# Products that nobody reads, on TensorE at the entry of three stages of a graph network kernel

**Trace summary.** How to read it: one execution, slowest core, us unless ns; L and a number is a source line. 1 busy time by engine, 2 the same in 40 slices (tenths; PEclk the granted TensorE clock), 3 DMA queues, 4 the chain that set the end, 5 groups by cost and what they waited for, 6 DMA issues and landing times. The chain is left out here.

```text
span 1231.0 us, 15627 instructions
## 1 busy us (share of the span) xinstructions
PE 1044.1 (85%) x4756; PEld 800.4 (65%) x4756; DVE 779.0 (63%) x1804; ACT 544.8 (44%) x914; POOL 798.3 (65%) x767
## 2 busy tenths in 40 slices
PE   4799888946489999995899989999799888498885
PEld 2587667735368888871577767777577666376663
DVE  7766666557466666623677745655577665288885
ACT  2455555622144444431344524444354343376663
POOL 5368888746777757437865644543666783488884
PEclk9799999988599999995899989999899999799998
DMA  8522222120343453216654322222434575456692
GB/s 264 178 65 76 62 67 77 43 64 1 76 70 103 98 170 102 77 54 210 191 164 137 116 76 87 88 85 87 120 110 154 189 242 178 147 169 198 207 318 95
DMA packets 91702, 154.28 MB, mean 125 GB/s; under 512 B 36562, under 2 KB 36812, under 8 KB 91370
## 3 DMA queue, kind: packets, MB, share of 16 engines
q0 software_dynamic: 37200, 79.00, 21.9%
q1 hardware_dynamic: 53056, 71.79, 17.4%
q10 hardware_dynamic: 1364, 2.50, 0.7%
HBM read 102.07 MB, written 67.95 MB: 138 GB/s over the span
## 5 line engine op out<-in xcount | busy, mean ns | idle before, releaser
L190 PE MATMUL n_mm<-w_dense_hi,n_hi 128*128 128x512 f32 (+1 forms) x236 | 105.0, 445 | 15.4 <-DVE n_h L1693 13.0
L190 PE MATMUL n_mm<-w_slot_hi,n_hi 128*128 128x512 f32 (+1 forms) x276 | 115.5, 418 | 0.0
L1575 POOL DMA_INDIRECT out<-n_s,node_of x39 | 40.0, 1026 | 115.4 <-ACT n_s L1644 58.7
L190 PE MATMUL n_mm<-w_slot_lo,n_hi 128*128 128x512 f32 (+1 forms) x276 | 109.5, 397 | 0.0
L190 PE MATMUL n_mm<-w_slot_hi,n_lo 128*128 128x512 f32 (+1 forms) x276 | 109.1, 395 | 0.0
L330 ACT ACTIVATE waste<-key_row,key_col 125x2500 bf16<-125x2500 f32 x40 | 94.7, 2369 | 5.7 <-PEq L160 5.7
L190 PE MATMUL n_mm<-w_dense_lo,n_hi 128*128 128x512 f32 (+1 forms) x236 | 94.8, 402 | 0.0
L190 PE MATMUL n_mm<-w_dense_hi,n_lo 128*128 128x512 f32 (+1 forms) x236 | 94.6, 401 | 0.0
L297 POOL DMA_INDIRECT order<-node_i,place_i x79 | 78.9, 998 | 24.1 <-issue 24.1
L1569 POOL TENSOR_TENSOR n_xs<-n_xs,half_c 128x512 f32<-128x512 f32 (+1 forms) x59 | 76.5, 1298 | 1.5 <-DMA n_xs<-in_x,node_of 0.2
L190 PEld LDWEIGHTS n_mm<-w_dense_hi,n_hi 128*128 128x128 f32 (+1 forms) x236 | 45.5, 193 | 42.7 <-issue 33.0
(11 more groups left out here) (377 smaller groups left out, 3292.6 us busy)
## 6 DMA issues: line engine op xcount, KB each, us to landing
neigh<-res SPq DMA_DIRECT2D x60, 256.0 KB, 3.1
x_src<-x SPq DMA_DIRECT2D x20, 256.0 KB, 2.0
z_rows<-z SPq DMA_DIRECT2D x20, 256.0 KB, 2.7
z_rows<-res SPq DMA_DIRECT2D x20, 256.0 KB, 2.1
n_xs<-x_src SPq DMA_DIRECT2D x20, 256.0 KB, 3.1
x_mid<-n_x SPq DMA_DIRECT2D x19, 256.0 KB, 2.7
m_mid<-n_h SPq DMA_DIRECT2D x19, 256.0 KB
n_xs<-x_mid SPq DMA_DIRECT2D x19, 256.0 KB, 3.0
```

The costliest lines, as they stand in the source:

```text
L190: last = nc.tensor.matmul(bank[0:m, :], a[:, k, 0:m], b[:, k, :], start=(n == 0), stop=(n == 3 * KC - 1))
L1575: self.pool.indirect_dma_start(out, bass.IndirectOffsetOnAxis(ap=node_of[0:m, c:c + 1], axis=0), s2[c % NS][0:m, :], None, bounds_check=se ...
```

**Old kernel.**

- median of 3 runs: 1232.94 us
- the profiled execution's own time: 1232.74 us
- its span: 1231.0 us
- TensorE matmul (PE) busy: 1044.1 us, 85%
- TensorE weight load (PEld) busy: 800.4 us, 65%
- VectorE (DVE) busy: 779.0 us, 63%
- GpSimd (POOL) busy: 798.3 us, 65%
- ScalarE (ACT) busy: 544.8 us, 44%

**Task.**

```python
# N = 10000 nodes, E = 2500 edges (src, dst; dst sorted), D = 512, 8 heads, all float32
def reference(x, src, dst, edge_attr_8, edge_weight, node_vec, ...):
    h = layernorm(x) * ln_g + ln_b
    q, k, v = h @ Wq + bq, h @ Wk + bk, h @ Wv + bv
    att = segment_softmax((q[src] * k[dst]).sum_per_head * HD**-0.5 * edge_attr_8, src)
    values = segment_sum(att * v[dst], src, N)
    x1 = layernorm(x + (x + (values @ W1 + b1) @ W2 + b2))
    def conv(a, W0, W1, b):
        return relu(node_vec[:, None] * (a @ W0) + segment_sum(edge_weight[:, None] * (a @ W1)[src], dst, N) + b)
    h2 = conv(conv(x1, W0_1, W1_1, b1), W0_2, W1_2, b2)
    return layernorm(x1 + (h2 + x1) * 0.5)
```

**Modification.** A helper makes matmuls of 128x128 by 128x512, `start` and `stop` both set, into a PSUM bank that no one reads before its next real product starts. It is called with 16 and three times 12 at the attention's entry, with 24 and six times 3 in the first sum, and with 40 ahead of the last stage: 134 matmuls. They wait for no semaphore and release none. Nothing else changes, and the output is the same.

```diff
+    def keep_running(bank, w, count):
+
+        for n in range(count):
+            nc.tensor.matmul(bank[:, :], w[:, n % KC, 0:P], w[:, n % KC, :], start=True, stop=True)
...
                     at(turn_v, a.later(1))
                     at(convolve_rows, a.later(-1))
                     at(turn_x, a)
+                    if a.c in (-2, -1, 0):
+                        keep_running(z_ps, dense1_w[0], 12)
+                keep_running(z_ps, dense1_w[0], 16)
                 tiles(pe, step, ET, UN, before=3, after=1)
...
                         if s.first and t + 4 < ET:
                             keys(t + 4)
+                        if s.first and t < 6:
+                            keep_running(mm2[1], dense1_w[0], 3)
...
                 for t in range(4):
                     keys(t)
+                keep_running(mm2[1], dense1_w[0], 24)
                 sums(sum1)
...
+                keep_running(mm[3], dense2_w[0], 40)
                 for k in range(0, LAST + 1):
                     last(turn, k)
                     last(dense, k - 1)
```

**Predicted.** It took other engines, not PE, to set the pace at each entry while PE's clock is low. Its terms, 1.1 + 1.7 - 1.0 = plus 1.8 us, gave 1234.7 us, range 1230.8 to 1238.2.

**Effect.** The edit cost 0.59% of the run time.

The changed kernel takes 1240.79 us (median of 5 runs, 1238.6 to 1241.22); the kernel before, in the same comparison, 1233.41 us. One of its five executions took 2104.92 us and is not in the ratio. The ratio is 1.0059 with a 95% interval of 1.0045 to 1.0074: slower by some 7.3 us. The forecast was 1234.7 us and reached to 1238.2; the time lies above it.

What follows compares the result with a forecast made beforehand.

Steps and rivals of the forecast that it cites:

- its three terms: Attention plus 1.1 us, first sum plus 1.7 us, last stage minus 1.0 us.
- Plus 1.1 us in the attention: Attention's entry: last 12 products cost 4.0 us, against 1.8 us earlier first tile and some 1.1 us saved by the clock.
- about nine slow starts: Between 332.77 and 336.77 us: nine starts 0.44 us apart, then 0.23 us; so a cold PE raises its clock after about nine.
- The 24 hold back the seventh gather by 1.7 us, and that passes to the end: First sum: done at 569.7 us, GpSimd's seventh gather needs it at 568.02 us; every node tile 1.7 us later.
- Minus 1.0 us in the last stage: Last stage: after the forty products the first product ends 1.1 us sooner, GpSimd's first write comes 1.0 us earlier.
- The forecast's way to a faster kernel: Clock outlives the wait for x, first sum's delay is absorbed: minus 0.3, 0, minus 1.0 us, about 1230 us; faster 0.18.

**Why the prediction was wrong.**

It forecast plus 1.8 us, with no measurable difference as the likeliest outcome; measured were 1240.79 us against 1233.41 us. The sign of each of its three terms held. Both costs were too small, the one in the attention by far; the size of the gain stays open.

**The main cause.** Unread products on TensorE cost where they stand between the end of its wait and work that other engines wait for. The last twelve of the attention's entry stand behind the first transpose of x1 and ahead of the fourth sum, in a stage in which TensorE has no pause afterwards (busy 20.00 us of every 20 from 360 to 540 us before the change). With these twelve taken out and the other 122 left, the kernel took 1234.79 us, ratio 1.0010 (0.9995 to 1.0026) instead of 1.0059. They cost twice: 2.8 us at once (40.16 instead of 37.38 us from the stage's start to the second transpose of x1), and about 2.4 us from some 80 us later on, by a clash of VectorE and GpSimd that the delay brought about. Most of the rest is the 24 products ahead of the first sum.

**"Plus 1.1 us in the attention": mis-sized, 4.7 us in the trace.** Three things were in that step.
- The first tile was to come 1.8 us earlier through sums at full clock; it came 1.3 us earlier. The 16 products at the stage's start were to end near 323.2 us, 5.3 us into the stage. They took 6.42 us and ended 6.3 us into it, so the first sum's matmuls with wv started 6.65 us into the stage, and 5.74 us into it before.
- The last twelve were priced at 4.0 us, six at half clock, less 1.1 us saved by the clock: 2.9 us. They took 4.91 us, about eleven of them at half clock, and 1.3 us were saved: 3.6 us. TensorE had come back from a wait of 4.56 us, and the window behind it shows a granted clock of 0.58, near the lower level of 1.2 GHz, where the kernel before had 0.80. The forecast had read about nine slow starts at another place of the trace and took them as if fixed. With these twelve taken out, the stretch from the first transpose of x1 to the second took 13.11 us instead of 15.85, and 12.27 before the change: the twelve themselves added 2.7 us, about what twelve cost at 0.23 us each, since the work behind them had the slow pace when they were gone. The other 0.8 us is a half clock that lasted longer, and its cause stays open: in the four kernels with no unread product in the attention the same stretch took 12.26, 12.27, 12.30 and 13.85 us, so it varies with nothing changed. By the Trainium skill, "TensorE: Matmul & The Clock Gate", section "What's actually happening", the number of cold matmuls differs between runs of one kernel. The traces here agree: with one and the same attention, and a wait of 4.49 us in both, the full pace was back 3.7 us behind the transpose in one and 7.1 us behind it in the other. Net of the 1.3 us gained, the entry cost 2.3 us.
- What was not in it at all: another 2.4 us between 420 and 480 us. VectorE's subtraction of two SBUF tiles, 0.68 us otherwise, took 2.89 us and then 2.45 us where GpSimd's subtraction of 2.4 us had just started. GpSimd's work goes by its own pace (1.1 us later than before), VectorE's by TensorE's (4.1 us later), and the 2.95 us between them were gone; 1.8 us of both shifts is a later start of the stage. With the attention's products alone the kernel took 1238.13 us, ratio 1.0034, and its attention 242.80 us; with GpSimd's work moved another 3 us by three fills on top of that, 1236.20 us, ratio 1.0014, and 240.03 us, with no long VectorE subtraction left. That is one trace against one, and the two ratios' intervals (1.0021 to 1.0047 and 1.0005 to 1.0023) overlap at their ends; from the second transpose of x1 on, the stage took 202.7 and 202.9 us in the two traces with the twelve and no fills, and 200.1 to 201.1 us in six others. The Trainium skill, "SBUF — State Buffer", section "Who interferes with whom", has a VectorE instruction with two SBUF inputs and a GpSimd instruction that reads SBUF in contention for a port pair that the first to start holds for its whole instruction; the rows agree, with VectorE done 0.56 us behind the end of GpSimd's.

**"The 24 hold back the seventh gather by 1.7 us, and that passes to the end": right in mechanism, mis-sized, 2.4 us.** GpSimd's seventh gather waited 2.48 us for the first sum, 2.2 us over its usual gap. It is issued 0.85 us behind the sum's end (574.76 plus 1.02 us, against 576.63 us), where the forecast had it at once. With the first sum's products alone the kernel took 1236.67 us, ratio 1.0021, its stretch to the last stage 3.0 us more than before; with twelve in place of the 24, 1235.18 us, ratio 1.0003 (0.9993 to 1.0014). The sums' chain did run at 2.0 instead of 3.0 us a tile, and gave nothing, as said: GpSimd's issues pace that stretch.

**"Minus 1.0 us in the last stage": the sign fits, the size stays open.** The pair of traces gives 0.65 us for the stage, but over eight kernels it took 174.2 to 175.1 us in the three with the 40 products and 175.5 to 177.7 us in the five without. With the 40 products alone the kernel took 1233.52 us, ratio 0.9993 (0.9983 to 1.0004), which doesn't exclude 0. They were to end 11.0 us behind their start and ended 11.7 us behind it, so the first transpose came later than forecast.

**The range.** It rested on 1.8 us of three small terms of which two cost and one gained. Each cost was short, by 3.6 and 0.7 us, and the gain by 0.35 us; together 4.6 us, which with the 1.8 us makes the 6.4 us of the three stages. The rest, 0.9 us to the timed 7.3 us, is no more than scatter: the part ahead of the attention, which nothing touches, lay between 317.6 and 320.0 us in eight profiled kernels. The forecast's way to a faster kernel (minus 0.3, 0 and minus 1.0 us) adds up to 1231.6 us, not about 1230.

**What to carry to other kernels.**

Products that only keep TensorE's clock up may stand where TensorE waits in any case, and must end before the wait does: count from the instruction that is waiting for the first real result, here a gather on GpSimd or a sum in an engine that has no pause afterwards, and take all of them at half clock for that count. Behind a wait they are plain work on the path: here twelve added 2.7 us, 0.23 us each, in a stage without a pause. And when a delay moves one engine's loop against another's, look for pairs of instructions of VectorE and GpSimd that had only just missed each other: here such a pair doubled the attention's bill, and 3 us of added work on GpSimd took that half away.

**What the runs showed of the hardware that was not expected.**

- The same pause did not give the same delay. In two kernels with the same attention, TensorE waited 4.49 us and came back at the half-clock pace of 0.43 us a start; the pace of 0.23 us was back 3.7 us later in one trace (granted clock 0.80 from 345 to 350 us) and 7.1 us later in the other (0.50). Where twelve unread products stood behind a wait of 4.56 us, about eleven of them had the slow pace.
- A VectorE subtraction of 512 columns took 2.89, 2.87, 2.45 and 2.44 us beside a GpSimd subtraction of 1024 columns (2.4 us), and 0.68 us alone. Both sides can be held in turn: after the change VectorE's addition at 452.64 us took 1.45 us (0.69 us otherwise) beside GpSimd's cast of 452.51 us, GpSimd's next subtraction, from 453.63 us on, 2.71 us beside that addition, and VectorE's subtraction of 455.58 us 1.31 us beside that one.
- Not every clash costs. With the first sum's products alone two VectorE subtractions in the attention took 1.47 and 1.31 us, and from the second transpose of x1 on the stage took 200.53 us, where it took 200.52 before the change. One of 2.44 us, in the kernel with twelve products ahead of the first sum and none in the attention, went with 201.11 us. A part of what looks like scatter between kernels that differ elsewhere is the phase of two engines, and a larger one, 1.6 us in that kernel, how long the half clock lasts.
